# Sums of attention kept in SBUF with features on partitions, and turned back group by group

## The edit

The buffer `k.acc` (features on partitions, one column for each node, 128 columns wider than before) now holds the sums of the merged stage, and the stage's work buffers, which lay in it, get SBUF of their own. The join multiplies the slices the other way round, so that it makes the window with features on partitions; VectorE adds it into `k.acc` and `k.acc_s` (`add_window`), after it has cleared both at the start of the stage. The carried part, its one-hot, the copy to `nodes`, the store of a window and the load of a group are gone. For each group ScalarE copies its columns (`keep_columns`), TensorE turns them back into rows in PSUM (`fetch`), and VectorE normalizes from there. The bank for that is taken from layer 2, whose two PSUM buffers become one, so that layer 2 of an expert waits for the relu of the expert before it.

```diff
 COLS = -(-(N + P) // P) * P
+ACOLS = COLS + P
+assert N + AHEAD + P <= ACOLS and GCOLS * (GROUPS + 1) <= ACOLS
...
                                                              **dict(zip(names[1:], shape[1:])))
             return carve
 
-        carve = carver(k.acc[:].rearrange("p h n -> p (h n)"))
-        xt, xs = carve(2 * H, GCOLS), carve(H, GCOLS)
-        onehot, carry_hot, join_hot = carve(2 * BT, SLICE), carve(2, P), carve(2, P)
-        slices = carve(ROW1)
-        nodes = [carve(ROW1) for _ in range(2)]
-        xn = carve(GROUP, ROW1)
-        gate_t = carve(GROUP, P, rows=X)
+        xt, xs = a.sb("xt1", [P, 2 * H, GCOLS]), a.sb("xs1", [P, H, GCOLS])
+        onehot, join_hot = a.sb("onehot1", [P, 2 * BT, SLICE]), a.sb("join_hot1", [P, 2, P])
+        slices = a.sb("slices1", [P, ROW1])
+        xn = a.sb("xn1", [P, GROUP, ROW1])
+        columns = xn[:].rearrange("p t d -> p (t d)")[:, 0:H * GCOLS].rearrange("f (h t p) -> f h t p", h=H, t=GROUP)
+        columns_s = a.sb("columns_s1", [HEADS, GROUP, P])
+        gate_t = a.sb("gate_t1", [X, GROUP, P])
...
-        p1, p2 = ([v.rearrange("p (c n) -> p c n", c=CH) for v in banks[i:i + 2]] for i in (2, 4))
+        p1, p2 = ([banks[i].rearrange("p (c n) -> p c n", c=CH) for i in pair] for pair in ((2, 3), (4, 4)))
+        window_ps = banks[0][:, 0:(H + 1) * P].rearrange("p (h n) -> p h n", n=P)
+        rows_ps = banks[5].rearrange("p (t d) -> p t d", t=GROUP)
+        den_ps = fin_ps[:, 0:GROUP * HEADS].rearrange("p (t h) -> p t h", t=GROUP)
...
 
             def keep_slices(b):
                 act.wait_ge(done, b + 1)
-                act.copy(slices, win).then_inc(sliced, 1)
-
-            def move_window(b, par):
-
-                act.wait_ge(windowed, b + 1)
-                if not (isinstance(b, int) and b == 0):
-                    act.wait_ge(kept, 16 * b)
-                act.copy(nodes[par], win).then_inc(moved, 1)
-
-            def keep_window(b, par):
-                _, base = nc.values_load_multi_w_load_instructions(
-                    k.base16[0:1, cols(b, 1)], engines=[act.engine], min_val=0, max_val=COLS - P,
-                    skip_runtime_bounds_check_because="edge_tables clamps every base to 0..COLS-P")
-                act.wait_ge(moved, b + 1)
-                act.dma_start(k.sums_d[cols(base[0] + AHEAD, P), :], nodes[par]).then_inc(kept, 16)
+                act.copy(slices[:], win).then_inc(sliced, 1)
+
+            def keep_columns(j):
+                act.wait_ge(windowed, STEP * j + LAG)
+                if not (isinstance(j, int) and j == 0):
+                    act.wait_ge(xn_turned, j)
+                act.copy(columns, k.acc[:, :, cols(GCOLS * j, GCOLS)].rearrange("f h (p t) -> f h t p", t=GROUP))
+                act.copy(columns_s[:], k.acc_s[:, cols(GCOLS * j, GCOLS)].rearrange("f (p t) -> f t p", t=GROUP)
+                         ).then_inc(columns_kept, 1)
 
             def load_sums(j):
                 if not (isinstance(j, int) and j == 0):
                     act.wait_ge(xn_turned, j)
-                act.dma_start(xn, group_rows(k.sums_d, j)).then_inc(s_load, 16)
+                act.dma_start(xn[:], group_rows(k.sums_d, j)).then_inc(s_load, 16)
...
                         relu(1, j2, e)
-                    if window and u == 0:
-                        move_window(b - 1, 1 - par)
...
                         relu(2, j2, e)
                 for j2, r in work_of:
                     if r == 0:
-                        if window:
-                            act.wait_ge(kept, 16 * b)
-                        load_sums(j2)
+                        if on_chip:
+                            keep_columns(j2)
...
             def slice_sums(b, par, half, m, n):
                 pe.wait_ge(hots, b + 1)
                 if not (isinstance(b, int) and b == 0):
-                    pe.wait_ge(moved, b)
...
                 ins.then_inc(done, 1)
 
             def join(b, par):
-                first = isinstance(b, int) and b == 0
                 pe.wait_ge(sliced, b + 1)
-                ins = pe.matmul(win, join_hot[:, par, :], slices, start=True, stop=first)
-                if not first:
-                    ins = pe.matmul(win, carry_hot[:, par, :], nodes[1 - par], start=False, stop=True)
-                ins.then_inc(windowed, 1)
+                for h in range(H):
+                    pe.matmul(window_ps[:, h, :], slices[:, h * P:(h + 1) * P], join_hot[:, par, :],
+                              start=True, stop=True)
+                pe.matmul(window_ps[0:HEADS, H, :], slices[:, D:ROW1], join_hot[:, par, :], start=True, stop=True
+                          ).then_inc(laid, 1)
+
+            def fetch(j):
+                pe.wait_ge(columns_kept, j + 1)
+                if not (isinstance(j, int) and j == 0):
+                    pe.wait_ge(bias_added, j)
+                for t in range(GROUP):
+                    for h in range(H):
+                        pe.transpose(rows_ps[:, t, h * P:(h + 1) * P], columns[:, h, t, :], k.ident[:])
+                for t in range(GROUP):
+                    ins = pe.transpose(den_ps[:, t, :], columns_s[:, t, :], k.ident[0:HEADS, 0:HEADS])
+                ins.then_inc(rows_back, 1)
 
             def layer1(j, e):
...
-                if not (isinstance(j, int) and j == 0 and e < 2):
-                    pe.wait_ge(k2, X * j + e - 1)
+                if not (isinstance(j, int) and j == 0 and e == 0):
+                    pe.wait_ge(k2, X * j + e)
                 for c in range(CH):
                     for h in range(CH):
...
+            def period(b, par, half, m, n, j, p, mine, prev, gathers, window, on_chip):
                 work_of = parts(j, p, mine, prev)
                 for u in range(2):
                     for j2, e in experts(work_of, u, LAYER1):
                         layer1(j2, e)
                     if window and u == 0:
                         join(b - 1, 1 - par)
+                    for j2, r in work_of:
+                        if on_chip and u == 1 and r == TURN:
+                            fetch(j2)
                     for j2, e in experts(work_of, u, LAYER2):
                         layer2(j2, e)
...
                                   off[par][:, 0:BT].unsqueeze(2).broadcast_to([P, BT, SLICE]), ALU.is_equal)
-                for hot, t in ((carry_hot, CARRY), (join_hot, JOIN)):
-                    ins = dve.tensor_scalar(hot[:, par, :], k.iota[:], off[par][:, t:t + 1], None, ALU.is_equal)
-                ins.then_inc(hots, 1)
+                dve.tensor_scalar(join_hot[:, par, :], k.iota[:], off[par][:, JOIN:JOIN + 1], None, ALU.is_equal
+                                  ).then_inc(hots, 1)
+
+            def add_window(b):
+                _, base = nc.values_load_multi_w_load_instructions(
+                    k.base16[0:1, cols(b, 1)], engines=[dve.engine], min_val=0, max_val=ACOLS - AHEAD - P,
+                    skip_runtime_bounds_check_because="a node's number is below N")
+                dve.wait_ge(laid, b + 1)
+                if not (isinstance(b, int) and b == 0):
+                    dve.wait_ge(windowed, b)
+                here, here_s = k.acc[:, :, cols(base[0] + AHEAD, P)], k.acc_s[:, cols(base[0] + AHEAD, P)]
+                dve.tensor_tensor(here_s, here_s, window_ps[0:HEADS, H, :], ALU.add)
+                dve.tensor_tensor(here, here, window_ps[:, 0:H, :], ALU.add).then_inc(windowed, 1)
 
             NORMS = 5 + group_norm_steps(GROUP) + GROUP - 1
             GATE_STEPS = 7
...
 
-            def norm(j):
+            def norm(j, on_chip):
                 st = Steps(dve, norm_steps, NORMS * j, k)
                 x3 = y_of(j, 0, GROUP)
-                dve.wait_ge(s_load, 16 * j + 16)
-                st.then(dve.tensor_scalar(rden[:], xn[:, :, D:ROW1], TINY, None, ALU.add))
+                if on_chip:
+                    dve.wait_ge(rows_back, j + 1)
+                else:
+                    dve.wait_ge(s_load, 16 * j + 16)
+                den, rows = (den_ps, rows_ps) if on_chip else (xn[:, :, D:ROW1], xn[:, :, 0:D])
+                st.then(dve.tensor_scalar(rden[:], den, TINY, None, ALU.add))
                 st.then(dve.reciprocal(rden[:], rden[:]))
-                per_head = xn[:, :, 0:D].rearrange("p t (h d) -> p t h d", h=HEADS)
-                st.then(dve.tensor_tensor(per_head, per_head, rden[:].unsqueeze(3).broadcast_to([P, GROUP, HEADS, HD]),
+                per_head, rows = (v.rearrange("p t (h d) -> p t h d", h=HEADS) for v in (xn[:, :, 0:D], rows))
+                st.then(dve.tensor_tensor(per_head, rows, rden[:].unsqueeze(3).broadcast_to([P, GROUP, HEADS, HD]),
                                           ALU.mult))
                 dve.wait_ge(y_load, 16 * j + 16)
                 st.then(dve.tensor_tensor(x3, x3, xn[:, :, 0:D], ALU.add))
...
                     gather_up(j2, e)
+                if window:
+                    add_window(b - 1)
                 if gathers:
```

(47 more changed lines are left out.)

## What the kernel has to compute

```python
def _L1_gnn_ref(x, edge_index, W, a_src, a_dst):
    x_proj = (x @ W).reshape(n, H, D)                    # 8 heads of 32
    e = alpha_src[row] + alpha_dst[col]
    e_exp = jnp.exp(e - m[col])
    s = jax.ops.segment_sum(e_exp, col, num_segments=n)
    att = e_exp / (s[col] + 1e-16)
    out = jax.ops.segment_sum(att[:, :, None] * x_proj[row], col, num_segments=n)

def _L1_ffn_ref(x, Wr, br, W1, ...):
    w = jax.nn.softmax(feat @ Wr + br, axis=-1)
    h = jax.nn.relu(_bn(jnp.einsum('bfd,edh->bfeh', x, W1) + b1, g1, be1, m1, v1))
    h = jax.nn.relu(_bn(jnp.einsum('bfeh,ehk->bfek', h, W2) + b2, g2, be2, m2, v2))
    y = jnp.einsum('bfeh,ehd->bfed', h, Wo) + bo
    return jnp.einsum('bfed,fe->bfd', y, w)

x = x + _L1_gnn_ref(_layernorm(x), edge_index, ...)
x = x + _L1_ffn_ref(_layernorm(x)[None], ...)[0]
```

## Baseline

| what | value |
|---|---|
| time, median of three runs | 4696.93 us |
| the profiled execution, own time | 4696.8 us |
| its span in the trace | 4694.9 us |
| PE (TensorE matmul) busy | 3550.5 us, 76% |
| POOL (GpSimd) busy | 3192.5 us, 68% |
| DVE (VectorE) busy | 1652.4 us, 35% |
| ACT (ScalarE) busy | 1105.4 us, 24% |
| moved by DMA | 542.24 MB, mean 115 GB/s |

### Its profile

The page is one execution under the profiler, slowest core; times in us unless marked ns, Lnnn a source line. Parts: engine busy times, 40 slices in busy tenths (PEclk is TensorE's granted clock), DMA queues, the critical chain, the costliest instruction groups (busy, mean ns, idle before and its releaser), DMA issues. The chain is left out here.

```text
span 4694.9 us, 66600 instructions
## 1 busy us (share of the span) xinstructions
PE 3550.5 (76%) x20836; PEld 3051.0 (65%) x20836; DVE 1652.4 (35%) x5500; ACT 1105.4 (24%) x2321; POOL 3192.5 (68%) x3331
## 2 busy tenths in 40 slices
PE   1877777777777777777996277777777887778778
PEld 1867777777777777776885155666556666656666
DVE  6434434343434343335666112222222222222222
ACT  3111111111111111114663022222222222222222
POOL 4777777777777777761222777777777777777771
PEclk7998889899988989988998588888888888888889
DMA  6344444444444444431112544444444444444441
GB/s 188 113 122 120 122 120 120 121 120 122 120 120 118 122 120 122 120 113 54 54 47 74 157 117 126 121 128 122 123 125 123 125 124 125 121 127 121 128 122 36
DMA packets 241546, 542.24 MB, mean 115 GB/s; under 512 B 61676, under 2 KB 108990, under 8 KB 241476
## 3 DMA queue, kind: packets, MB, share of 16 engines
q0 software_dynamic: 155392, 430.52, 32.8%
q10 hardware_dynamic: 50316, 66.06, 4.2%
q1 hardware_dynamic: 35768, 44.79, 3.0%
HBM read 481.66 MB, written 59.48 MB: 115 GB/s over the span
## 5 line engine op out<-in xcount | busy, mean ns | idle before, releaser
L1691 POOL DMA_INDIRECT ring<-table,index x1616 | 1543.4, 955 | 513.0 <-issue 477.1
L696 POOL DMA_INDIRECT ring<-xn,index x1588 | 1516.1, 955 | 489.3 <-issue 477.1
L824 PE MATMUL bank<-spare,ring 128*128 128x160 f32 x6448 | 1118.6, 336 | 505.7 <-DMA ring<-xn,index 436.5
L824 PEld LDWEIGHTS bank<-spare,ring 128*128 128x128 f32 x6448 | 1042.1, 217 | 562.9 <-issue 378.7
L1886 PE MATMUL bank<-ring,acc 128*32 128x264 f32 x3232 | 334.5, 582 | 376.9 <-DMA ring<-table,index 376.9
L1760 ACT ACTIVATE ework<-bank,bn 128x256 f32<-128x256 f32 x800 | 408.4, 561 | 632.1 <-PE bank L1907 449.7
L902 DVE TENSOR_SCALAR spare<-cell,scal 128x160 f32<-128x160 f32 x1612 | 508.8, 378 | 0.0
L1886 PEld LDWEIGHTS bank<-ring,acc 128*32 128x32 f32 x3232 | 151.4, 154 | 511.2 <-issue 502.3
L1907 PE MATMUL bank<-acc,wa 128*128 (+1 forms) x1600 | 429.5, 415 | 46.8 <-ACT acc L1751 46.8
L719 ACT COPY nodes<-bank 128x256 f32<-128x256 f32 x101 | 37.6, 372 | 1697.9 <-PE bank L838 1697.9
L1907 PEld LDWEIGHTS bank<-acc,wa 128*128 128x128 f32 x1600 | 323.8, 208 | 160.9 <-issue 109.1
(11 more groups left out here) (272 smaller groups left out, 3493.1 us busy)
## 6 DMA issues: line engine op xcount, KB each, us to landing
ring<-table,index POOLq DMA_INDIRECT x1616, 2.8
ring<-xn,index POOLq DMA_INDIRECT x1612, 2.7
sums<-acc ACTq DMA_DIRECT2D x101, 132.0 KB, 2.2
sums<-nodes ACTq DMA_DIRECT2D x101, 128.0 KB
acc<-sums ACTq DMA_DIRECT2D x25, 264.0 KB, 2.9
table<-frow SPq DMA_DIRECT2D x24, 264.0 KB, 2.9
nx<-in_x ACTq DMA_DIRECT2D x24, 256.0 KB
nsums<-sums ACTq DMA_DIRECT2D x24, 256.0 KB, 2.7
```

Of the source, the lines that this page charges most:

```text
L696: pool.indirect_dma_start(ring[:, m * BT + t, :], None, k.xn_d, bass.IndirectOffsetOnAxis(ap=index[m][:, t:t + 1], axis=0)).then_inc(got[m ...
L824: ins = pe.matmul(win[q][:, h, :], ring[:, m * BT + q * QUAD + t, h * P:(h + 1) * P], onehot[:, (q * QUAD + t) % HELD, :], start=(t == 0), ...
L1691: pool.indirect_dma_start(ring[:, par * BT + t, :], None, k.table1_d, bass.IndirectOffsetOnAxis(ap=index[par][:, t:t + 1], axis=0)).then_i ...
```

## On the chip

About level: a run takes 0.16% more time than it did.

The changed kernel took 4703.29 us, the median of 35 runs that lie between 4700.97 and 4708.33 us; the kernel before took 4695.73 us in 35 runs beside it. The ratio is 1.0016, with a 95% interval of 1.0011 to 1.0022: slower by 7.6 us, beyond the noise, though by less than 0.2%.

A forecast was written before the change was run, and what follows sets the result against it. The prediction took GpSimd's gathers to bound the merged stage, with added work mostly in slack and only the tail about 2 us longer: 4696.9 + 2 = 4699 us, between 4692 and 4712.

The forecast's parts named there:

- gathers bound the stage: Merged stage: GpSimd's 1,616 gathers, 1.26 us each, set its time; GpSimd hardly waits for anyone.
- the saved DMA round trip: Store and load of the sums: removing them shortens no wait that counts; in the tail it ended before the norm.
- the change leaves the gathers alone: GpSimd in the merged stage: the gathers stay as they are, with no lengthening counted.
- the addition of a window is free: VectorE in each period: the addition costs under 1.5 us, and VectorE is idle for most of the period.
- The tail: From the last gather's landing on: no slack, so the last group's norm begins about 2 us later.
- the pair at 0.48 us: Tail: the pair of additions after which the last group's norm began in the kernel before, taken as 0.48 us.
- the 1.0 us in its sum: Tail: subtracted from 3.0 us, for a layer-1 block and turning back, to give about 2 us later.
- TensorE's added work stays in its slack: Merged stage: two to three us more in four periods fit into some 12 us of TensorE's slack.
- the 1.3 us allowed: TensorE turning a group back into rows: four transposes at 0.9 us and two smaller ones, taken as 1.3 us.
- The rival named: Stage's start: clearing on VectorE costs some 27 us; if gathers stood still, about 4725 us; slower by over 0.2%: chance 0.15.

## Review

### Why the prediction was right in its time and incomplete in its reason

The forecast was 2 us more, with nothing but a longer tail behind it, and 7.6 us more were measured. The time fell into the stated range of 4692 to 4712 us because what was left out is small, and that is luck: beside the experiments the same change lost 15.7 us.

The main cause is this: the change moved a VectorE operation, the 128x512 comparison that makes the one-hots of the next batch and has both inputs in SBUF, to a worse moment against the gathers on GpSimd. Before, it started as soon as the join was done; now the addition of a window, 0.28 and 0.40 us long, stands ahead of it. With nothing changed but its place, ahead of that addition, the changed kernel took 4683.1 us where the kernel before took 4683.4; with the addition first it took 4698.8 where the kernel before took 4683.1. This is shown where the loss was 15.7 us; that the 7.6 us of the 35 pairs have the same cause is inferred from the traces.

- That gathers bound the stage, and that the saved DMA round trip brings nothing, held. The stage lasted as long as 1,616 gathers, an issue each, and a tail, while 20 MB less were moved; TensorE still waited 188 us of 1500 for landing rows.
- That the change leaves the gathers alone is the step that failed; their lengthening stood at nothing in the sum. The argument was that GpSimd hardly waits for anyone, read from its idle time (363 us of 1500, nearly all issue). That idle time did not change, but the stall is inside the busy time: a gather took 1.46 us in place of 0.95 when a one-hots' operation had started 0.04 us before it. Over the profiled execution gathers were stretched by 17.3 us, where it was 9.8 us before.
- That the addition of a window is free because VectorE is idle failed with it. The addition itself stretches nothing: its two operations, with one input in PSUM, were under way 127 ns after the start of 37 gathers of the changed kernel, and none of these took over 2 ns more than the median. It costs by what it pushes back. In the kernel before, the mere exchange of order among three operations, which put the large one last, cost 16.7 us (4700.1 against 4683.4), with no work added.
- The tail was forecast 2 us longer, as the norm of the last group now waits for a block of layer 1 and for the rows to be turned back. This norm started 2.4 us after the start of the pair of additions ahead of it, where it was 0.8 us: 1.6 us later. From the last gather's start to the end it is 96.8 us, and 97.9 us in a second trace, where it was 95.7: 1 to 2 us, right. The prediction put the pair at 0.48 us, which is one addition; it takes 0.88 us, and the 1.0 us in its sum is near that.
- That TensorE's added work stays in its slack held: between 3000 and 4500 us it waited 188 us for landing rows and 67 us for the norm, where it was 221 and 54. Turning a group back took 0.9 us (0.60 for four transposes, 0.28 for two small ones), less than the 1.3 us allowed.
- The rival named, that clearing 19,584 columns on VectorE stops the gathers, did not come about. The clearing took 16.5 us in three operations, less than the 27 us estimated:

```profile
2581.64 5.50 DVE L2268 MEMSET acc<- 128x6528 f32 x1 [1.31 <-issue]
2588.45 5.50 DVE L2268 MEMSET acc<- 128x6528 f32 x1 [1.31 <-issue]
2595.25 5.50 DVE L2269 MEMSET spare<- 8x6528 f32 x1 [1.30 <-issue]
```

The windows of the changed kernel (start and end, length, busy us of PE, PEld, DVE, ACT and POOL, each with its instructions, then clock, DMA share and GB/s) show GpSimd at its usual pace in it:

```profile
2580.00:2600.00 20.00, 4.35 (x38) 2.17 (x38) 16.08 (x5) 0.59 (x3) 15.12 (x17) 0.59 0.99 322
2600.00:2620.00 20.00, 4.63 (x38) 2.19 (x38) 4.43 (x11) 0.59 (x3) 15.13 (x17) 0.59 0.40 109
```

With 16.08 us of VectorE in the first of these 20 us and 4.43 in the second, GpSimd has the same 17 gathers and the same 15.1 us. So it is not VectorE's load that counts but the kind of operation and its start.

For the 35 pairs the sum comes out near: 8.1 us more of stretch under the one-hots, 1.1 us of tail, less about 0.5 us under an operation of the norm, which now reads PSUM and so has one SBUF input, make 8.7 us against 7.6 measured. But its terms come from one profiled execution of each kernel, and that of the changed kernel took 4695.8 us and not 4703.3, so that this is an estimate and no proof. On the chips of the experiments the loss was 15.7 us, and taking the two SBUF inputs away closed all of it (4682.9 against 4683.1) in the changed kernel, while it gave the kernel before 0.8 us. So the kernel before seems to have had, by luck, a place there in which the operation costs next to nothing; what gathers lost in the untraced runs is inferred from times, not shown, and why the two sets differ in their loss stays open.

### What to carry to other kernels

Where GpSimd issues the gathers that bound a stage, an engine with time to spare is not free: look at when VectorE's operations with two SBUF inputs start against the gathers, and read the gap between the mean and the median length of a gather, since such a stall counts as busy and not as a wait. Here one input in PSUM, or a scalar in place of a second tensor, kept an operation nearly harmless even where it took over three times as long. And before blaming what a change adds, try it with the old operations back in their old place.

### What the runs showed of the hardware

- The hold is sharp in time. An operation with two SBUF inputs that started before a gather lengthened it by as much as the operation still ran beyond 127 ns after the gather's start; one that started 0.3 us inside the gather left it alone; a second operation close behind the first kept the gather waiting, up to 2.17 us in place of 0.95.
- It goes one way. The one-hots' operations of the changed kernel that started 60 ns or more inside a gather took 672 to 691 ns, as did those that met none.
- One input in PSUM is enough to avoid it. In the eight traces, 1,486 gathers had a VectorE operation with one input in PSUM (128x512 and smaller) under way 127 ns after their start and none with two SBUF inputs, and all together they took 0.8 us less than at the median.
- Operations with one SBUF input and a scalar (128x32, and the 128x128 one behind them) under way at the same moment mostly did little: in the changed kernel that used them, 52 of 210 gathers so covered were stretched by more than 0.04 us, all 210 together by 5.2 us.
- The gathers have two levels: the median of one was 949 ns in three traces and 946 in five, in both gather stages of a trace alike. The starts lie 1254 or 1251 ns apart in the median, and over the 3,228 gathers of both stages that makes about 10 us. If the untraced runs beside it were at 949, it is enough to explain why the profiled execution of the changed kernel, at 946, was 7.5 us faster than they, and it would explain part of why the profiled executions of the kernel before beside the experiments took 4698.0 and 4696.5 us and its other runs 4681 to 4688. No level of an untraced run is on record, and what sets the level was not tried and stays open.
